# Two reorderings on ScalarE in a graph-attention and graph-convolution kernel

## The diff under test

In ScalarE's part of a step two instructions change places with their neighbours, together with their waits. The exponential of tile n+1 comes ahead of the rounded half of tile n-2 (after it, before). The score of tile n+3 comes ahead of the normalisation of tile n-1 (after it, before). No instruction is added, removed or resized.

```diff
             def step(b, half, u, t):
                 n = b * T + t
+                if live(b, t, 1):
+                    k = (t + 1) % SR
+                    wait(act, pt_done, n * 2 + 2)
+                    act.wait_ge(negmax_done, n + 2)
+                    nc.scalar.activation(prob[:, :], score[:, k % ZR, :], ACT.Exp,
+                                         bias=neg_max[:, k:k + 1],
+                                         accum_out=row_sum[:, k:k + 1]).then_inc(exp_done, 1)
                 if live(b, t, -2):
                     k, s = (t - 2) % T, slot(u, t, -2)
                     if isinstance(b, int) and n in (2, 6):
...
                     act.wait_ge(x1_ready, n - 1)
                     nc.scalar.activation(x1s_hi[:, t % 2, :], x1[:, s, :], ACT.Copy,
                                          scale=dis[:, k:k + 1]).then_inc(x1s_rounded, 1)
-                if live(b, t, 1):
-                    k = (t + 1) % SR
-                    wait(act, pt_done, n * 2 + 2)
-                    act.wait_ge(negmax_done, n + 2)
-                    nc.scalar.activation(prob[:, :], score[:, k % ZR, :], ACT.Exp,
-                                         bias=neg_max[:, k:k + 1],
-                                         accum_out=row_sum[:, k:k + 1]).then_inc(exp_done, 1)
                 k = adjT_step(b, t - 2)
...
-                if live(b, t, -1):
-                    k, s = (t - 1) % SR, slot(u, t, -1)
-                    act.wait_ge(shift_done, n)
-                    nc.scalar.activation(x1[:, s, :], x1[:, s, :], ACT.Identity, scale=rstd[:, k:k + 1],
-                                         bias=shift[:, k:k + 1]).then_inc(x1_ready, 1)
                 if live(b, t, 3):
...
                     nc.scalar.activation(score[:, (t + 3) % ZR, :], s2b[:, :], ACT.Identity,
                                          bias=s12[:, par, tz, 0:1]).then_inc(z_ready, 1)
 
+                if live(b, t, -1):
+                    k, s = (t - 1) % SR, slot(u, t, -1)
+                    act.wait_ge(shift_done, n)
+                    nc.scalar.activation(x1[:, s, :], x1[:, s, :], ACT.Identity, scale=rstd[:, k:k + 1],
+                                         bias=shift[:, k:k + 1]).then_inc(x1_ready, 1)
                 if batch_live(b - 1) and t >= 4:
                     normalize_out(b - 1, 1 - u, t - 4)
```

## The computation

```python
def gnn0(x, W, a, beta, mask):            # attention
    h = einsum('bnc,cf->bnf', x, W)
    s1, s2 = einsum('bnf,f->bn', h, a1), einsum('bnf,f->bn', h, a2)
    e = leaky_relu(s1[:, :, None] + s2[:, None, :], negative_slope=0.2)
    att = softmax(e * mask[None], axis=2)
    return elu(einsum('bij,bjf->bif', att, h) + beta * h)

def gnn1(x, adj, weight, bias):           # graph convolution
    deg = adj.sum(axis=1)
    dis = where(deg > 0, rsqrt(deg), 0.0)
    norm_adj = adj * dis[:, None] * dis[None, :]
    return einsum('nm,bmo->bno', norm_adj, x @ weight) + bias

x = layernorm(x + gnn0(x, W, a, beta, adj))
x = layernorm(x + gnn1(x, adj, weight, bias))
```

## Baseline

| what | value |
|---|---|
| time, median of 3 runs (lowest to highest) | 547.76 us (546.09 to 549.42) |
| profiled execution: its own time, and its span | 547.5 us, 545.4 us |
| busy over the span: TensorE, weight loads, VectorE, ScalarE, GpSimd | 486.6, 444.2, 467.0, 415.1, 444.2 us |
| busy from 120 to 300 us: the same five | 174.05, 160.88, 161.95, 149.45, 158.78 us |
| busy from 60 to 90 us: the same five | 24.73, 22.09, 26.87, 20.62, 28.25 us |
| granted TensorE clock from 120 to 300 us | 1.00 of full speed |

### One profiled run, no edit

One profiled execution on the slowest core, in us unless ns is written; L12 is line 12 of the kernel. 1 busy time (PEld: TensorE's weight loads), 2 busy tenths in 40 slices (PEclk: granted clock), 3 DMA queues, 4 the chain that ended last, 5 costly groups with the idle time before them and its releaser, 6 DMA issues. The chain is left out here.

```text
span 545.4 us, 10466 instructions
## 1 busy us (share of the span) xinstructions
PE 486.6 (89%) x3416; PEld 444.2 (81%) x3416; DVE 467.0 (86%) x1138; ACT 415.1 (76%) x771; POOL 444.2 (81%) x752
## 2 busy tenths in 40 slices
PE   3387698999999999999999999999999999889974
PEld 3276686898998899898989899889989899779954
DVE  4989987989889988989899988989898988998725
ACT  2548667788787978788887888787987878897642
POOL 0158999798899979997999889997989889978863
PEclk9758999999999999999999999999999999999988
DMA  6931220111013101310014100310103001200102
GB/s 226 385 123 65 78 78 19 61 40 39 22 40 118 38 20 40 128 46 23 20 39 137 30 31 22 135 40 20 41 36 121 1 20 40 98 2 19 40 22 77
DMA packets 16904, 35.18 MB, mean 64 GB/s; under 512 B 2000, under 2 KB 2128, under 8 KB 16848
## 3 DMA queue, kind: packets, MB, share of 16 engines
q1 hardware_dynamic: 16848, 34.48, 18.4%
HBM read 26.08 MB, written 8.39 MB: 63 GB/s over the span
## 5 line engine op out<-in xcount | busy, mean ns | idle before, releaser
L732 PE MATMUL bank_att<-h_hi,pt_hi 128*128 128x256 f32 x512 | 148.9, 291 | 9.8 <-DVE pt_lo L674 9.8
L732 PE MATMUL bank_att<-h_lo,pt_hi 128*128 128x256 f32 x512 | 145.5, 284 | 0.0
L732 PE MATMUL bank_att<-h_hi,pt_lo 128*128 128x256 f32 x512 | 145.4, 284 | 0.0
L732 PEld LDWEIGHTS bank_att<-h_hi,pt_hi 128*128 128x128 f32 x512 | 98.0, 191 | 20.4 <-issue 15.7
L732 PEld LDWEIGHTS bank_att<-h_lo,pt_hi 128*128 128x128 f32 x512 | 98.1, 192 | 0.1
L732 PEld LDWEIGHTS bank_att<-h_hi,pt_lo 128*128 128x128 f32 x512 | 98.0, 191 | 0.0
L760 PE MATMUL bank_acc<-adjT_hi,x1s_hi 128*128 128x512 f32 x256 | 78.8, 423 | 9.7 <-DVE gt_lo L558 6.0
L591 DVE SCALAR_TENSOR_TENSOR score<-score 128x1024 f32<-128x1024 f32 x64 | 85.5, 1336 | 1.8 <-ACT score L499 1.3
L674 DVE TENSOR_TENSOR pt_lo<-bank_pt,pt_hi 128x512 fp32r<-128x512 f32 x128 | 82.0, 680 | 1.3 <-ACT pt_hi L484 0.6
L847 PE MATMUL bank_pt<-ident,prob 128*128 128x128 f32 x512 | 68.6, 278 | 14.8 <-DVE prob L582 10.5
L474 ACT ACTIVATE elu<-bank_att,per_row 128x256 f32<-128x256 f32 x64 | 30.4, 475 | 67.0 <-PE bank_att L732 57.3
(11 more groups left out here) (118 smaller groups left out, 1186.3 us busy)
## 6 DMA issues: line engine op xcount, KB each, us to landing
xT_sb<-xT_d SPq DMA_DIRECT2D x32, 256.0 KB, 2.7
x<-x_d SPq DMA_DIRECT2D x32, 256.0 KB, 3.6
out_d<-x SPq DMA_DIRECT2D x32, 256.0 KB, 2.0
adj_sb<-adj_d SPq DMA_DIRECT2D x8, 512.0 KB, 8.0
x<-adjT_d SPq DMA_DIRECT2D x8, 512.0 KB, 3.6
s2b<-W_d SPq DMA_DIRECT2D x1, 256.0 KB, 2.9
s2b<-a_d SPq DMA_DIRECT2D x1, 256.0 KB, 5.0
score<-W_d SPq DMA_DIRECT2D x1, 256.0 KB, 6.1
```

The lines of the kernel that those rows point to most:

```text
L732: mm = pe.matmul(bank, lhs[l](p), rhs[r](p), start=first and j == 0, stop=last and j == len(passes) - 1, skip_group_check=skip)
```

## Measured

Run time went up by 3.8%.

The changed kernel took 568.14 us (567.23 to 569.1), against 547.03 us before in the same comparison: a ratio of 1.0379, with a 95% interval of 1.034 to 1.0419. The change costs 21 us. The profiled execution has a span of 565.1 us, 19.7 us more than before.

The account below looks back on a forecast made before the run. TensorE was taken as nearly full, with GpSimd's delays in a batch's later four steps reaching it through VectorE. A loss of 8.4 us less 5.2 won gave about 3 us slower: 551 us, range 543.5 to 558.

Parts of the forecast that it names:

- the right sign: Whole kernel: slower, forecast at 551 us, with a chance of 0.50 for slower by over 0.5%.
- TensorE is nearly full, and a delay of GpSimd in the later four steps reaches it through VectorE: Mid-run, TensorE is busy 174.05 of 180 us; VectorE waits 22.4 us in 27 waits for GpSimd's residual.
- The exponential comes sooner, and up to 5.2 us of VectorE's waits are won: On ScalarE, probabilities come about 0.5 us sooner; VectorE's 14 waits for the exponential, 5.2 us, are the most to win.
- The score's move ends almost no wait: In ScalarE's order the score moves 0.6 us forward, which was claimed to end almost no wait.
- The loop of remainder, chain, output normalisation, exponential and half: GpSimd's 4.90 us plus ScalarE's three instructions make 7.54 us against 7.15; 0.4 us lost a step, 8.4 us in all.
- The strongest way to the other side: GpSimd's later start is swallowed, the loop never closes on TensorE, 5.2 us remain won: 543 us; faster by over 0.5%: 0.22.

## Looking back

### Why the prediction had the right sign and the wrong size

**The main cause.** The exponential's new place costs all of it: with the exponential alone moved ahead of the rounded half the kernel took 568.32 us, ratio 1.0356 (1.0326 to 1.0386). It lengthens GpSimd's round in the later steps of a batch. In one round GpSimd adds the residual, makes the remainder from ScalarE's rounded half, works through a chain of small operations on columns of 1 or 2 elements (two powers among them), and comes to its next residual, which VectorE waits for. From step 4 to step 7 three rounds took 7.53, 7.15 and 7.02 us before and 7.88, 8.43 and 8.26 after. That makes 2.87 us of the 2.95 us that a middle batch is longer. Two things lengthen the round.

- The rounded half comes late. ScalarE makes it behind the exponential now, GpSimd waits 0.63 to 0.85 us for it in each of the three rounds, and the chain stands behind the remainder in GpSimd's order. With ScalarE's output normalisation moved behind the rounded half, so that the half comes sooner again, the changed kernel took 561.24 us, and its batch shrank by 1.21 us.
- GpSimd's small operations collide with VectorE's scans of the score, which last 1.22 us. Before, in the last two rounds, VectorE waited about 0.4 us for the exponential ahead of its first scan, and in that gap GpSimd's power got through in 0.55 us (the operation behind it still met the scan and took 1.04 and 0.91 us). With the exponential sooner the scan comes sooner too, and an operation that starts with it or during it can take about 1 us more. The kernel before, with the output normalisation moved behind the exponential, so that the exponential comes sooner and the half no later, took 557.25 us, ratio 1.0184 (1.0163 to 1.0206). Its batch is 1.65 us longer, though GpSimd waits for no rounded half in the last two rounds; there its power lasts 1.61 and 1.41 us.

In the changed kernel itself the collisions fall on other rows: in the second round the power is still 0.55 us long, and the operation ahead of it (variance plus a constant) takes 1.17 us instead of 0.19; in the last one the power takes 1.41 us. There the way from a residual to the chain takes 1.73 us more over the three rounds, and the chain 1.14 us more, worked out from the starts of the rows. So which of the two costs more depends on how they are told apart: no run has the late half without the early exponential.

By the runs the collision costs 10 us, and the late half on top of it 7 to 8. The rest, some 3 us of the 21, was not assigned to either; 2.1 us lie in the first three rounds of the last batch (21.74 us against 19.62), and their cause stays open.

**The steps of the prediction.**

- *TensorE is nearly full, and a delay of GpSimd in the later four steps reaches it through VectorE.* This held. VectorE's statistics waited 45.9 us over the span for the residual (27.3 before), and TensorE's first product of a middle batch waited 1.70 us for VectorE's split of the next input, which stands behind those statistics. In the kernel before that wait was 0.23 us (before, then after):

```profile
287.69 0.39 PE L732 MATMUL bank_pt<-w_hi,xs_hi 128*128 128x258 f32 x1 [0.23 <-DVE xs_lo L528]
...
295.39 0.39 PE L732 MATMUL bank_pt<-w_hi,xs_hi 128*128 128x258 f32 x1 [1.70 <-DVE xs_lo L528]
```

- *The exponential comes sooner, and up to 5.2 us of VectorE's waits are won.* This step failed, with its sign. The waits went from 5.2 to 0.3 us, but the time didn't fall by them. That wait was idle time of VectorE in which GpSimd could work; with the exponential sooner and the half no later, the kernel before got 10 us slower. The exponential also comes 0.40 us sooner by its rows (280.16 and 279.76), not 0.5.
- *The score's move ends almost no wait.* This held: alone it took 546.87 us, ratio 0.9984 (0.9966 to 1.0003).
- *The loop of remainder, chain, output normalisation, exponential and half is 7.54 us, which loses 0.4 us a step in three steps, 8.4 us in all.* This step failed in its size, and with it the sum. The loop exists: in the last round ScalarE waits 0.87 us for the output's shift, and GpSimd 0.63 us for the half. But it is 8.21 us long. GpSimd's part is 5.47 us, from the remainder's start at 279.35 to the last shift's end at 284.82, where 4.90 us were taken over from the kernel before: one operation stood still during a scan (1.17 us where others of its kind take 0.19), while another lost a collision (0.19 us, 0.63 before). ScalarE's part was sized rightly (2.62 us against 2.64); the rest is 0.12 us from engine to engine. The three rounds lost 0.35, 1.28 and 1.24 us instead of 0.4 each, and a middle batch 2.95 instead of 1.2.
- *The strongest way to the other side: a later start of GpSimd is swallowed, because its other instructions are long only where they overlap VectorE's.* It pointed at the right interaction. Some time was swallowed, as in the operation that lost its collision, but the shifted timing added more than it took away: GpSimd was busy 11.1 us longer for the same work. The 543 us of this rival lay just below the stated range, which began at 543.5.

A missing step was that the durations of GpSimd's rows are not its own. Rows of 0.55 and 0.19 us were carried over unchanged into another timing, where the same operations take 1.41 and 1.17 us.

### What to carry to other kernels

Before a wait is counted as a gain, look at what the other engines do in it: here 0.4 us of waiting of VectorE let a short operation of GpSimd through that otherwise stood still for 1 us. When one line of GpSimd shows two durations (0.55 and 1.6 us here), line up its starts with VectorE's long operations, and don't carry its time from one order of work to another. An order on one engine is best judged by the rings that it closes: list each step from a result back to itself over all engines, and compare the period with that of the bound engine.

### What the runs showed of the hardware

GpSimd's power on one column lasts 0.55 us where it starts 0.39 us ahead of VectorE's scan of 128 x 1024 elements. Where it starts within 0.02 us of the scan it lasts 1.60 to 1.62 us, near the scan's 1.22 us and its own time one after the other (1.77). The stall stands in the row's busy time and not in its idle time. It goes the other way too: in the changed kernel a scan that started 0.20 us behind the start of GpSimd's remainder lasted 1.76 us instead of 1.22. The Trainium skill, "SBUF — State Buffer", section "SBUF: two separate sides", says that the port pair which VectorE and GpSimd share is held for a whole instruction and that the other engine fully blocks, also where VectorE reads two inputs from SBUF against a GpSimd operation that reads SBUF. The trace agrees: the scan, whose two inputs are both the score in the code, lasts 1.22 us, and the power that starts with it ends 0.4 us behind the scan's end. That it is the port, and nothing else that the two engines share, is argued from the page and not shown by a run.

An added wait is no sure cure. In the changed kernel with the output normalisation behind the rounded half (561.24 us), VectorE's scan was held until the power was done. The power was back at 0.55 us, but operations behind it took 1.05 and 1.71 us where they ran into the scans, and the kernel took 569.95 us.
